# Graph and temporal convolution over 48 samples: x loaded in three column pieces, topology groups in pairs, and the x sums and the first x split at other units

### Which function is being tuned?

```python
xm = x.mean(axis=2)
def subset(Ai, c1w, c1b, c2w, c2b, c3w, c3b, rw, rb):
    inp = _conv1x1(rw, rb, x)
    x1 = jnp.einsum('rc,ncv->nrv', c1w, xm) + c1b[:, None]
    x2 = jnp.einsum('rc,ncv->nrv', c2w, xm) + c2b[:, None]
    m = jnp.tanh(x1[:, :, :, None] - x2[:, :, None, :])
    Af = jnp.einsum('or,nruv->nouv', c3w, m) + c3b[:, None, None]
    Af = Af * alpha[0] + Ai[None, None]
    return jnp.einsum('ncuv,nctv->nctu', Af, inp)
y = jax.vmap(subset)(A, ...).sum(0)                     # three subsets
y = jax.nn.relu(gbn_s * y + gbn_b + x)
# two branches: 1x1 convolution, relu, temporal convolution of 5 taps (dilation 1, 2)
# one branch: 1x1 convolution, relu, max over three steps; one branch: 1x1 convolution
out = jnp.concatenate(outs, axis=1)
return jax.nn.relu(out + x)
```

### Which lines change?

The load of x for the sample after next is issued in three pieces of columns, the same as those of the output's stores, both channel blocks in one transfer. Each piece waits only for the store of its own columns, and stands at unit 17, 23 or 27 of SyncE's list; before, both transfers (one for each channel block) stood at unit 27 behind all three stores. The first split of x of the sample after next (`x_high` on ACT, with `x_low` of POOL one unit later) moves from unit 34 to 32. The seven partial sums of x on POOL move from units 12, 13, 16, 18, 19, 22, 24 to 16, 17, 21 to 25. The five topology groups of four joints stood at units 1, 3, 5, 7, 9; now groups 0 and 1 stand at unit 1, 2 and 3 at unit 4, and 4 at unit 7.

```diff
-TOP_AT = {1: 0, 3: 1, 5: 2, 7: 3, 9: 4}
+TOP_AT = {1: (0, 1), 4: (2, 3), 7: (4,)}
...
-LOAD_AT = 27
-XH0_AT = 34
-XSUM_AT = {q: i for i, q in enumerate((12, 13, 16, 18, 19, 22, 24))}
+LOAD_AT = {17: 0, 23: 1, 27: 2}
+XH0_AT = 32
+XSUM_AT = {q: i for i, q in enumerate((16, 17, 21, 22, 23, 24, 25))}
...
-        out_stored = [sem(f"out_stored{i}") for i in range(NX)]
+        out_stored = [[sem(f"out_stored{i}{w}") for w in range(NW)] for i in range(NX)]
...
-            def load(n, r):
-                for cb in range(CB):
-                    sp.dma_start(xb[r][:, cb, :], x[n, cb * P:(cb + 1) * P, :]).then_inc(x_loaded[r], 16)
+            def load(n, r, w):
+                cols = cols_of(WIN[w])
+                sp.dma_start(xb[r][:, :, cols],
+                             x[n, :, cols].rearrange("(b c) f -> c b f", b=CB)).then_inc(x_loaded[r], 16)
...
-                    if more and n >= 1 and q == LOAD_AT:
-                        rm = before(r)
-                        sp.wait_ge(out_stored[rm], (h if r else h - 1) * (16 * NW) + 16 * NW)
-                        load(n + 2, rm)
+                    if more and n >= 1 and q in LOAD_AT:
+                        rm, w = before(r), LOAD_AT[q]
+                        sp.wait_ge(out_stored[rm][w], (h if r else h - 1) * 16 + 16)
+                        load(n + 2, rm, w)
...
-                    pool.wait_ge(x_loaded[r], h * 32 + 32)
+                    pool.wait_ge(x_loaded[r], h * (16 * NW) + 16 * NW)
...
-                    act.wait_ge(x_loaded[r], h * 32 + 32)
+                    act.wait_ge(x_loaded[r], h * (16 * NW) + 16 * NW)
...
-                    if head and q in TOP_AT and TOP_AT[q] % 2 == 0:
-                        take_top(n, TOP_AT[q])
+                    if head and q in TOP_AT:
+                        take_top(n, TOP_AT[q][0])
...
-                    if head and q in TOP_AT and TOP_AT[q] % 2 == 1:
-                        take_top(n, TOP_AT[q])
+                    if head and q in TOP_AT and len(TOP_AT[q]) > 1:
+                        take_top(n, TOP_AT[q][1])
...
                     if head and q in TOP_AT:
-                        topologies(n, TOP_AT[q])
+                        for j in TOP_AT[q]:
+                            topologies(n, j)
```

More of the change, by code:

```diff
@@ L321, in store @@
                 sp.dma_start(out[n, :, cols].rearrange("(b c) f -> c b f", b=CB),
-                             xb[r][:, :, cols]).then_inc(out_stored[r], 16)
+                             xb[r][:, :, cols]).then_inc(out_stored[r][w], 16)
             def step(n, h, r, head, tail, ahead, more):
@@ L347, in _ @@
             sp.dma_start(st_rows, rows_in.partition_broadcast(P)).then_inc(rw_loaded, 16)
-            load(0, 0)
+            for w in range(NW):
+                load(0, 0, w)
             sp.dma_start(c12T[:, :, :], c12).then_inc(consts_loaded, 16)
@@ L357, in _ @@
                 sp.dma_start(dst, src).then_inc(rows_loaded, 16)
-            load(1, 1)
-            load(2, 2)
+            for w in range(NW):
+                load(1, 1, w)
+            for w in range(NW):
+                load(2, 2, w)
             zeros = yT[:, :, :, :].rearrange("p b t i -> p (b t i)")[:, 0:(HB - KA) * T].rearrange("p (k t) -> p k t", t=T)
@@ L372, in _ @@
             for r in range(NX):
-                sp.wait_ge(out_stored[r], NS // NX * 16 * NW)
+                for w in range(NW):
+                    sp.wait_ge(out_stored[r][w], NS // NX * 16)
         @block.gpsimd
```

### What did one profiled run look like?

The page is one execution under the profiler, slowest core; times in us unless marked ns, Lnnn a source line. Parts: engine busy times, 40 slices in busy tenths (PEclk is TensorE's granted clock), DMA queues, the critical chain, the costliest instruction groups (busy, mean ns, idle before and its releaser), DMA issues.

```text
span 4023.0 us, 114014 instructions
## 1 busy us (share of the span) xinstructions
PE 3683.4 (92%) x45792; PEld 3345.7 (83%) x45792; DVE 3066.7 (76%) x5020; ACT 2567.3 (64%) x4657; POOL 1463.7 (36%) x1012
## 2 busy tenths in 40 slices
PE   6999999899999999899989999999989999899996
PEld 5888888888888888888888888888878888888885
DVE  3677777777877777787787787777777777787787
ACT  3566666666666666666666666666666666666664
POOL 3433333334333343333333343333333433333330
PEclk9999999999999999999999999999999999999998
DMA  7787788777886788777877788778877778677873
GB/s 249 230 254 220 236 249 253 231 239 235 251 254 216 235 247 253 225 244 242 251 241 231 232 252 252 218 237 251 252 229 241 236 238 258 207 240 245 252 222 122
DMA packets 903284, 952.64 MB, mean 237 GB/s; under 512 B 19534, under 2 KB 656434, under 8 KB 890422
## 3 DMA queue, kind: packets, MB, share of 16 engines
q1 hardware_dynamic: 902710, 944.71, 75.4%
HBM read 511.70 MB, written 432.93 MB: 235 GB/s over the span
## 4 chain that ended last, share of the span: by engine, by line
issue 63%; POOL 24%; PE 9%; DVE 3%; ACT 1%; POOLq 1%; DMA 1%; DVEq 0%; SPq 0%; ACTq 0%
POOL x_sum L392 13%; POOL x_low L379 7%; POOL h_low L397 4%; PE ps_inp L737 2%; PE ps_inp L738 1%; PE ps_inp L739 1%; PE ps_tr L788 1%; DVE z L643 1%; PE ps_tr L773 1%; DMA inpT<-inp_by_row 1%; PE ps_c L737 0%; DVE z L651 0%; PE ps_c L738 0%; PE ps_c L739 0%; PE ps_m L737 0%
## 5 line engine op out<-in xcount | busy, mean ns | idle before, releaser
L737 PE MATMUL ps_inp<-x_high,rw_high 128*128 128x384 f32 (+1 forms) x3456 | 1221.0, 353 | 275.9 <-POOL x_low L379 248.8
L379 POOL TENSOR_TENSOR x_low<-x,x_high 128x768 fp32r<-128x768 f32 (+1 forms) x288 | 625.9, 2173 | 1806.3 <-ACT x_high L425 1806.3
L738 PE MATMUL ps_inp<-x_low,rw_high 128*128 128x384 f32 (+1 forms) x3456 | 1158.2, 335 | 0.0
L739 PE MATMUL ps_inp<-x_high,rw_low 128*128 128x384 f32 (+1 forms) x3456 | 1156.5, 335 | 0.0
L434 ACT ACTIVATE inp<-ps_inp,derived 128x384 f32<-128x384 f32 (+1 forms) x1104 | 612.0, 559 | 740.4 <-PE ps_inp L739 735.5
L737 PEld LDWEIGHTS ps_inp<-x_high,rw_high 128*128 128x128 f32 x3456 | 671.1, 194 | 368.6 <-issue 291.5
L738 PEld LDWEIGHTS ps_inp<-x_low,rw_high 128*128 128x128 f32 x3456 | 673.9, 195 | 0.0
L739 PEld LDWEIGHTS ps_inp<-x_high,rw_low 128*128 128x128 f32 x3456 | 670.3, 194 | 0.0
L479 ACT ACTIVATE h<-ps_h,derived 64x136 f32<-64x136 f32 x1536 | 565.3, 368 | 158.4 <-PE ps_h L739 142.1
L617 DVE TENSOR_SCALAR inp<-ps_inp,derived 128x384 f32<-128x384 f32 (+1 forms) x624 | 370.7, 594 | 256.0 <-PE ps_inp L739 245.6
L631 DVE COPY yT<-ps_tr 113x512 f32<-113x512 f32 x384 | 264.2, 688 | 375.3 <-PE ps_tr L788 373.8
(11 more groups left out here) (60 smaller groups left out, 5880.2 us busy)
## 6 DMA issues: line engine op xcount, KB each, us to landing
inpT<-inp_by_row SPq DMA_DIRECT2D x384, 1024.0 KB, 8.3
inp_by_row<-inp SPq DMA_DIRECT2D x480, 576.0 KB, 4.8
x<-in_x SPq DMA_DIRECT2D x96, 1088.0 KB, 8.0
out<-x SPq DMA_DIRECT2D x96, 748.0 KB, 5.8
inp_by_row<-inp SPq DMA_DIRECT2D x96, 384.0 KB, 4.2
out<-x SPq DMA_DIRECT2D x48, 680.0 KB, 5.8
inp_by_row<-yT SPq DMA_DIRECT2D x6, 832.0 KB, 8.6
inpT<-in_rw SPq DMA_DIRECT2D x1, 768.0 KB, 4.0
```

The lines of the kernel that those rows point to most:

```text
L379: nc.gpsimd.tensor_tensor(chunk(xl[k % 2], k), by_joint(r, k), chunk(xh[k % 2], k).bitcast(F32), ALU.subtract).then_inc(xl_ready, 1)
L737: nc.tensor.matmul(out, w[0], a[0], start=first, stop=False)
L738: nc.tensor.matmul(out, w[0], a[1], start=False, stop=False)
L739: return nc.tensor.matmul(out, w[1], a[0], start=False, stop=last)
```

### How fast was the old version?

| what | value |
|---|---|
| median of three runs | 4025.15 us (4014.88 to 4026.8) |
| the profiled execution: its time, its span | 4024.8 us, 4023.0 us |
| busy PE / DVE / ACT / POOL | 3683.4 / 3066.7 / 2567.3 / 1463.7 us |
| mean granted clock of TensorE | 0.961 |
| DMA, mean rate | 237 GB/s |
| loads of x: 96 issues of 1088 KB | 8.0 us to landing (median) |
| stores of the output: 96 of 748 KB, 48 of 680 KB | 5.8 us to landing |
| reads back of the products: 384 of 1024 KB | 8.3 us to landing |

### Faster or slower?

Run time went up by 0.73%.

| | before | after |
|---|---|---|
| median | 4020.89 us (8 runs, 4011.73 to 4026.8) | 4050.16 us (8 runs, 4038.42 to 4063.24) |
| ratio, 95% interval | | 1.0073, 1.0058 to 1.0088 |
| mean granted clock of TensorE | 0.961 | 0.974 |
| busy PE / DVE | 3683.4 / 3066.7 us | 3661.7 / 3137.0 us |

The account below looks back on a forecast made before the run. PE was taken to bound the kernel except at each step's end, where it waits for POOL. 2.3 + 1.2 - 1.0 = 2.5 us over 47 steps, 118 us, gave 3907 us, range 3790 to 4035 us.

Parts of the forecast that it names:

- the topology groups in pairs: Topology products, formed in pairs at fewer units: claimed to save next to nothing, with no cost counted.
- The gain at the step's end: PE's pause for POOL before unit 0: split ahead of unit 33's copy lets PE begin earlier, 2.3 us a step.
- the landing of the load: Before ACT's split: last piece of x, issued at 2013.5, lands in 5.8 us, at 2019.3, before the split near 2020.0.
- The clock: After the pause at the step's end: a shorter pause keeps part of 2.4 us lost at half speed, 1.2 us.
- The cost of the pieces: Graph products: two pieces of x travel while DMA engines are 0.98 busy; PE waits 1 us a step.
- The strongest way to a slower time: Reads fall behind by the whole 5 us every step and PE pauses there: 4096 us; chance of slower 0.14.

### Why was the prediction wrong?

The forecast was 3907 us, faster by 118 us; measured were 4050 us, slower by 29 us.

**The main cause is a term that was left at nothing: the topology groups in pairs.** The forecast said that pairing them saves next to nothing, and gave it no cost. With the pairs alone the kernel before took 4117.0 us instead of 4023.7 us (ratio 1.0227, 1.0208 to 1.0245); with the pairs undone the changed kernel took 3954.3 us instead of 4050.2 us. So they cost 93 to 96 us, more than all the rest of the change gained. The mechanism: `take_top` of groups 1 and 3 moved up with the products, to units 1 and 4 of VectorE's list. VectorE works its list in order; in one step read from the trace it reached those places 2.45 and 2.01 us before PE had the groups ready, and did nothing meanwhile. Its waits for topologies went from 19.0 to 227.9 us. The time is missing later: VectorE's own work in units 2 to 8 (turning y, the additions, 3 us of pooling) follows each of the two waits without a pause that could take them up, so its addition of the plain branch comes late, and PE, which must have that PSUM bank free, waits 0.67 us in unit 3 and 1.61 us in unit 8 of nearly every step, 121.4 us in all against 14.0 us. The test of the mechanism: with pairs on PE but VectorE's two copies at units 3 and 6, its waits for topologies fell to 1.6 us and the time to 3990.3 us; 60 of the 96 us are this wait in program order. The other 36 us go with the pairs too: PE still waited 1.38 us a step at unit 8, of which some 0.45 us comes back because the stretch around it is shorter with the pairs (29.43 us without the wait, against 29.88 us). Why that wait stays is open.

That VectorE waits in order is also what the Trainium skill says, in PSUM — Partial Sum Buffer, Engine vs sequencer instructions: the queues of ScalarE, VectorE and GpSimd are strict FIFO. The trace agrees: VectorE was idle for 2.45 us in front of one copy, while the addition behind it, whose input had been turned by 2046.95, ran only at 2050.01.

**The gain at the step's end was there, smaller than forecast.** The forecast counted 2.3 us a step by letting ScalarE's first split of x start before the copies of units 33 and 34, bounded by those copies. With the pairs undone the stretch from unit 29 to unit 0 took 11.82 us instead of 13.26 us, 1.44 us less. The path is the one that was named: PE's pause for GpSimd (4.6 us a step) became pauses of 0.85 and 1.96 us in front of units 35 and 0, and but for 13 steps, told below, unit 0 began 0.05 us after ScalarE's copy of unit 34. Where ScalarE also had no wait for the load (14 of the 41 steps over which the means are taken), unit 0 began 8.88 us after unit 30 instead of 11.52 us: 2.6 us, a little more than the forecast counted. Two things took the rest.

What was mis-sized is the landing of the load. The forecast let the last piece leave when the load had left before, and counted on it being there before the split's turn. It left 1.8 us later (0.1 us before unit 30 begins, on average, against 1.9 us before it), because it waits for the last store, which now lands in 8.3 us instead of 5.8 us (medians) beside the second piece. It took 4.8 us itself. ScalarE waited for it in 28 steps, 30.4 us in all, 0.7 us a step.

What was not counted is the start of the program's loop over three samples. In the 13 steps in which it starts anew PE began unit 0 only 1.3 to 1.9 us after ScalarE's copy, with no wait that the profile shows; spread over all steps that is 0.5 us. In the kernel before nothing of this is seen: there PE began 0.13 us after GpSimd's low part in these steps as in the others. So 2.6 - 0.7 - 0.5 = 1.4 us. These two are read from the trace; no run removed either.

**The clock gave back about what was counted.** The forecast took 1.2 us a step. With the pairs undone the mean granted clock rose from 0.961 to 0.977 and the stretch from unit 0 to unit 12, whose work is unchanged, took 29.88 us instead of 30.80 us: 0.92 us. In that stretch the granted clock was at its lower level, 1.2 GHz of 2.4 GHz, for 4.2 us a step before and for 2.2 us with the pairs undone; over the whole span for 312 us and 184 us. PE was idle 4.6 us at once ahead of that stretch before, and in two shorter pauses with the pairs undone.

**The cost of the pieces was right in size, and mostly not by the path that was named.** The forecast counted 1.0 us a step of waits for the reads where the graph products are formed. With the pieces alone the stretch from unit 12 to 29 grew from 38.01 to 38.96 us, and the kernel took 4062.1 us instead of 4023.7 us (ratio 1.0095, 1.0072 to 1.0119). But PE's waits for the reads grew only from 7.0 to 13.5 us in all, 0.14 us a step; pauses with no wait that the profile shows grew from 22.2 to 40.8 us, 0.4 us a step; the rest is open. That the size came out is luck.

**Pieces and split need each other.** The pieces alone cost 0.95%. The split and the sums without the pieces cost 0.56% (4043.8 us), since ScalarE then waits for the load with two of PE's copies behind. Pieces and split together gain 1.8% (3952.8 us). The forecast saw that the load has to be there, and even in pieces it often is not: the whole load lands on average 7.2 us after unit 30 begins (kernel before), the last of the pieces 4.9 us after (changed kernel), and ScalarE, where it had no wait, began the split 4.4 us after. With the split moved ahead ScalarE waited 131.5 us in all for the whole load and 30.4 us for the pieces. The sums at their new units changed nothing that these runs can tell (0.9824 with them, 0.9821 without).

By the forecast's own terms, then: 1.44 + 0.92 us gained against 0.94 us lost is 1.42 us a step, and 47 steps make 67 us; measured without the pairs were 69 us. The pairs took 96 us from that. The forecast's 118 us were not there even without them: 0.9 us a step was missing at the step's end and 0.3 us at the clock.

The strongest way to a slower time was named as late reads in the graph products, at 5 us a step. It was not what happened: PE's waits for the reads are 12.8 us in the whole span of the changed kernel.

### What carries over to other kernels?

When the producer's work moves up in its list and the copies out of PSUM move with it, look at where the consuming engine will stand: in an engine that works in order, a copy that comes 2 us too early holds up all that is behind it, and the price appears on another tile, units later. So leave the copy where its product is ready, and read the waits of the consumer, not of PE alone. And when a load and its first use are moved, time the two together: each half of this one made the kernel slower, both made it 1.8% faster.

### What did the runs show of the hardware?

With the load in pieces, two of which travel while PE forms the graph products, PE also stood idle longer with no wait that the semaphores show: "issue" in front of the graph products was 22.2 us in the kernel before and 40.8 us with the pieces alone. In the trace a pause of this kind follows a packet of 16 KB on a DMA queue that the profile calls "instruction". The transfers from 2009.0 to 2011.9 in the kernel with the pieces alone (queue: packets, MB, share of the 16 engines' time), and PE at the end of that stretch:

```profile
q1 hardware_dynamic: 893, 0.73, 100.5%
q8 instruction: 1, 0.02, 1.9%
```

```profile
2011.84 0.85 PE L793 MATMUL ps_tr<-inpT,top 51*17 51x128 f32 x38 [1.70 <-issue]
```

The packet ran from 2009.52 to 2010.41 while the 16 engines were full, and PE was idle until 2011.84. In both traces every one of these pauses in the graph products over 0.3 us (19 before, 36 with the pieces) ended 2.2 to 2.7 us after the start of such a packet. With the pairs undone, the 13 pauses in front of unit 0 where the loop starts anew ended 2.7 to 3.2 us after one. Each trace has 394 such packets, most of them with no such pause behind them. That PE waits for its instructions in these pauses is the reading that fits; no run was made for it.
